# A graph-network kernel: order of its edge counts in PSUM and SBUF, and order of the work at its beginning

### Which function is being tuned?

```python
h = relu(layernorm(x))
coeff = w_comp[etype]                                   # (E, 4)
msg = sum_b coeff[:, b] * (h[src] @ weight[b]) * edge_weight
x = x + relu(segment_sum(msg, dst) + bias)
h = relu(layernorm(x))
def sage(x, W_l, b_l, W_r):
    mean = segment_sum(x[src], dst) / max(count(dst), 1)
    return mean @ W_l + b_l + x @ W_r
h = relu(sage(h, W1_l, b1, W1_r))
x = x + sage(h, W2_l, b2, W2_r)
```

### What was edited?

Three parts.

- The counts of a window lie in PSUM ordered by source block, then node, as their fp8 tile has them; the index row `iota_q` to which VectorE compares is filled to match. ScalarE's copy thus writes runs of 8 adjacent bytes, where it wrote single bytes 64 apart.
- A window's comparisons are issued in turn (row, column, row, column, row, column) in place of three rows and then three columns.
- The beginning is reordered: normalization moves ahead of the keys, over 128 partitions in two halves, its squares are taken on ScalarE, the table is stored between two sign passes, and the seven gathers of key rows move behind the first two groups of the table's gathers.

```diff
-            pool.iota(iota_w_i[:, :], [[1, WCOL]], base=0, channel_multiplier=0).then_inc(pool_consts, 1)
+            pool.iota(iota_w_i[:, :], [[1, NBLK], [NBLK, WD]], base=0, channel_multiplier=0).then_inc(pool_consts, 1)
 ...
-                        act.activation(a_half[:, s // HW, :, (s % HW) * WD:(s % HW + 1) * WD].rearrange("p b d -> p d b"),
-                                       win.rearrange("p (d b) -> p d b", b=NBLK), ACT.Copy, saturate=True)
+                        act.activation(a_half[:, s // HW, :, (s % HW) * WD:(s % HW + 1) * WD],
+                                       win.rearrange("p (b d) -> p b d", d=WD), ACT.Copy, saturate=True)
 ...
                 for v in range(WVIS):
                     dve.tensor_scalar(row_hot[:, j, v, :], iota_l[:, :], keys[:, 2 * u + j, v, 1:2], None,
                                       ALU.is_equal)
-                if j == 0:
-                    dve.wait_ge(key_rel_ready, it * U + (u + 1))
-                b = bass.ds(dve.snap(blk, min_val=0, max_val=NBLK - 2), 1)
-                for v in range(WVIS):
+                    if (j, v) == (0, 0):
+                        dve.wait_ge(key_rel_ready, it * U + (u + 1))
 ...
                     ins = dve.tensor_scalar(col_hot[:, j, v, :], iota_q[:, :], key_rel[:, u % 2, j, v:v + 1], None,
                                             ALU.is_equal)
```

The beginning on GpSimd, ScalarE and VectorE (`KEYS_AFTER` is 2, `U` is 8):

```diff
 # GpSimd
-            pool.wait_ge(tile_cnt_ready, 1)
-            pool.wait_ge(keys_stored, 16)
-            for c in range(WC):
-                pool.indirect_dma_start(key_rows[:, c, :], None, keys_dram, ...).then_inc(key_rows_in, 16)
-            pool.wait_ge(table_stored, 16)
+            pool.wait_ge(table_stored, 32)
             pool.wait_ge(tiles_stored, 32)
-            gathers(0, idx_ready)
+            for u in range(KEYS_AFTER):
+                gather_group(0, idx_ready, 0, u)
+            pool.wait_ge(tile_cnt_ready, 1)
+            pool.wait_ge(keys_stored, 16)
+            for c in range(WC):
+                pool.indirect_dma_start(key_rows[:, c, :], None, keys_dram, ...).then_inc(key_rows_in, 16)
+            for u in range(KEYS_AFTER, U):
+                gather_group(0, idx_ready, 0, u)
+            with pool.Fori(1, STEPS) as it:
+                for u in range(U):
+                    gather_group(0, idx_ready, it, u)
 # ScalarE
+            for h in range(2):
+                js = slice(h * XH, min(NBLK, (h + 1) * XH))
+                act.wait_ge(mid_ready, h + 1)
+                act.activation(xc[:, js, :], norm_mid[:, js, :], ACT.Square).then_inc(squared, 1)
 ...
             for c in range(WC):
-                if c == WC - 2:
-                    act.wait_ge(var_ready, 1)
-                    act.activation(stat[0:XP, 3, :], stat[0:XP, 2, :], ACT.Sqrt).then_inc(std_ready, 1)
+                if c == 3:
+                    act.wait_ge(table_rows_ready, 1)
+                    act.dma_start(tables[0][0:P * XN, :].rearrange("(p j) d -> p j d", p=P),
+                                  xc[:, 0:XN, :]).then_inc(table_stored, 16)
+                    act.dma_start(tables[0][P * XN:N, :], xc[0:XREST, XN, :]).then_inc(table_stored, 16)
 ...
             act.wait_ge(table_rows_ready, 1)
-            act.dma_start(tables[0].rearrange("(p j) d -> p j d", p=XP), xc[0:XP, :, :]).then_inc(table_stored, 16)
 # VectorE: new order
+            # thresholds; mean and x - mean (two halves); tiles_ready; keys; sums of squares; table rows; meta
```

More of the change, by code:

```diff
@@ L53, in gnn_kernel @@
     XMAX = -(-N // WIN)
-    XP = 125
-    XN = N // XP
+    XN = N // P
+    XREST = N - XN * P
+    KEYS_AFTER = 2
+    XH = (XN + 2) // 2
     ST = U * TPG
@@ L75, in gnn_kernel @@
     HROW = 112
-    assert XP * XN == N and NR * TPG == P and D == 64 and WP * WC == NW and NW * WD == NBLK * P
+    assert XN + 1 == NBLK and 0 < XREST < P and NR * TPG == P and D == 64 and WP * WC == NW and NW * WD == NBLK * P
     assert CH * HDST == 512 and TRIPS * NBUF == FULLC and RESTH > 0
@@ L178, in gnn_kernel @@
         iota_w_i = arena_coef[:, 3 * TALL + NW:3 * TALL + NW + WCOL].bitcast(i32)
+        iota_l_i = arena_coef[:, 3 * TALL + NW + WCOL:3 * TALL + NW + WCOL + P].bitcast(i32)
         tile_high = arena_win[:, NW:NW + TALL]
@@ L181, in gnn_kernel @@
         rows_flat = rows[:, :, :, :].rearrange("p u t d -> p (u t d)")
-        blk_of_i = rows_flat[:, 2 * P:2 * P + TALL].bitcast(i32)
+        blk_of_i = arena_cols[:, 0:TALL].bitcast(i32)
         tiles_t = rows_flat[0:BLK, 0:2 * P].rearrange("p (k t) -> p k t", k=2)
         key_rows = arena_rows[0:WP, 0:WC * SUB * 2].rearrange("p (c f) -> p c f", f=SUB * 2)
-        norm_mid = arena_rows[0:XP, 0:XN * D].rearrange("p (j d) -> p j d", d=D)
+        norm_mid = arena_rows[:, 0:NBLK * D].rearrange("p (j d) -> p j d", d=D)
         xb = arena_rows[:, 0:NBLK * D].rearrange("p (b d) -> p b d", d=D)
@@ L202, in gnn_kernel @@
             "p (b c) -> p b c", c=H3W)
-        node_rows_a = sb("node_rows_a", [P, XN, D], f32)
-        xa = node_rows_a[0:XP, :, :]
+        node_rows_a = sb("node_rows_a", [P, XN + 2, D], f32)
+        xa = node_rows_a[:, 0:NBLK, :]
         g_rows = node_rows_a[:, 0:NBLK, :]
@@ L209, in gnn_kernel @@
             "p (k t) -> p k t", k=2)
-        xc = sb("xc", [P, XN, D], f32)
+        xc = sb("xc", [P, NBLK, D], f32)
         right1 = xc[:, 0:NBLK, 0:HID]
@@ L233, in gnn_kernel @@
         nodes_i = sb("nodes_i", [1, STEPS - 2], i32)
-        stat = sb("stat", [P, 4, XN], f32)
+        stat = sb("stat", [P, 4, NBLK], f32)
         recip_cnt = sb("recip_cnt", [P, NBLK], f32)
@@ L257, in gnn_kernel @@
         s_xa = sem("s_xa")
+        mid_ready = sem("mid_ready")
+        squared = sem("squared")
         s_comp = sem("s_comp")
@@ L370, in gnn_kernel @@
         BUF2 = [(FULLC - n) % NBUF for n in range(NBUF)]
-        POOL_CONSTS = 17
+        POOL_CONSTS = 18
         def late_from(c):
@@ L384, in _ @@
             for dram, tile, s in ((dst, dst_rows, s_dst), (src, src_rows, s_src), (weight_e, wgt_rows, s_wgt)):
+                if s is s_wgt:
+                    sp.wait_ge(s_src, 48)
                 sp.dma_start(tile[:, 0:full, :],
@@ L404, in load_types @@
                                  rows_t[:, t, :, :].to_broadcast([NR, U, SUB])).then_inc(types_loaded, 16)
-            sp.wait_ge(types_stored, 32)
-            load_types(0)
             sp.wait_ge(tiles_ready, 1)
@@ L423, in _ @@
             sp.dma_start(base_bc[:, :], meta_dram[0:1, :].to_broadcast([P, GALL])).then_inc(meta_back, 16)
+            sp.wait_ge(types_stored, 32)
+            load_types(0)
             sp.wait_ge(table_rows_ready, 1)
@@ L548, in _ @@
             pool.iota(wbase_i[:, :], [[WCOL, NW]], base=0, channel_multiplier=0).then_inc(pool_consts, 1)
-            pool.iota(iota_w_i[:, :], [[1, WCOL]], base=0, channel_multiplier=0).then_inc(pool_consts, 1)
+            pool.iota(iota_l_i[:, :], [[1, P]], base=0, channel_multiplier=0).then_inc(pool_consts, 1)
+            pool.iota(iota_w_i[:, :], [[1, NBLK], [NBLK, WD]], base=0, channel_multiplier=0).then_inc(pool_consts, 1)
             pool.memset(ident[:, :], 0.0).then_inc(pool_consts, 1)
             pool.memset(from_parts[:, :], 0.0).then_inc(pool_consts, 1)
-            pool.wait_ge(pool_consts, 13)
+            pool.wait_ge(pool_consts, 14)
             pool.affine_select(out=ident[:, :], in_=ident[:, :], compare_op=ALU.not_equal, fill=1.0, base=0,
@@ L589, in gathers @@
                         gather_group(k, ready, it, u)
-            gathers(0, idx_ready)
+            for u in range(KEYS_AFTER):
[3 more added lines that the diff above has]
+            for c in range(WC):
+                pool.indirect_dma_start(
+                    key_rows[:, c, :], None, keys_dram,
+                    bass.IndirectOffsetOnAxis(ap=tile_cnt_i[0:WP, c:c + 1].bitcast(u32), axis=0),
+                ).then_inc(key_rows_in, 16)
+            for u in range(KEYS_AFTER, U):
[3 more added lines that the diff above has]
+                    gather_group(0, idx_ready, it, u)
             pool.wait_ge(fault_known, 1)
@@ L595, in _ @@
                 for k in (1, 2):
-                    pool.wait_ge(table_stored, 32 * k + 16)
+                    pool.wait_ge(table_stored, 32 * k + 32)
                     gathers(k, idx_ready_sage)
@@ L601, in _ @@
         def _(act):
-            act.dma_start(xa, x.rearrange("(p j) d -> p j d", p=XP)).then_inc(s_xa, 16)
+            act.dma_start(xa[:, 0:XN, :], x[0:P * XN, :].rearrange("(p j) d -> p j d", p=P)).then_inc(s_xa, 16)
             act.wait_ge(s_pad, 4)
+            act.dma_start(xa[0:XREST, XN, :], x[P * XN:N, :]).then_inc(s_xa, 16)
             for t in range(TPG):
@@ L618, in _, with copy_cols @@
             act.sem_inc(early_read, 1)
-            for n in range(8):
+            act.wait_ge(pool_consts, POOL_CONSTS)
+            act.activation(stat[:, 3, 0:1], eps[:, 0:1], ACT.Sqrt)
+            def copy_cols(n):
```

(49 more changed lines are left out.)

### What does the profiler show before the change?

How to read it: one execution, slowest core, us unless ns; L and a number is a source line. 1 busy time by engine, 2 the same in 40 slices (tenths; PEclk the granted TensorE clock), 3 DMA queues, 4 the chain that set the end, 5 groups by cost and what they waited for, 6 DMA issues and landing times.

```text
span 2388.9 us, 64765 instructions
## 1 busy us (share of the span) xinstructions
PE 1735.7 (73%) x16490; PEld 1134.1 (47%) x16491; DVE 1573.6 (66%) x7261; ACT 1871.9 (78%) x3221; POOL 1554.6 (65%) x1598
## 2 busy tenths in 40 slices
PE   1377777777767676777767777777777777769999
PEld 1244444444444444444444444444444444456665
DVE  6677677777777777777777777777777777733200
ACT  3389989898989899898989898999989898921000
POOL 1777777777777777777777777777777777700000
PEclk8566676676676767676676666767667676669999
DMA  5322232323222222322222222222232323358284
GB/s 146 102 61 61 60 67 59 68 59 68 59 59 67 59 60 59 67 59 68 60 67 59 64 62 60 63 62 61 60 68 59 67 60 68 58 138 305 74 297 166
DMA packets 301458, 196.20 MB, mean 82 GB/s; under 512 B 182769, under 2 KB 247705, under 8 KB 300925
## 3 DMA queue, kind: packets, MB, share of 16 engines
q1 hardware_dynamic: 242679, 136.61, 20.1%
q0 software_dynamic: 50512, 52.28, 11.8%
q10 hardware_dynamic: 8000, 5.00, 0.7%
HBM read 145.31 MB, written 49.20 MB: 81 GB/s over the span
## 4 chain that ended last, share of the span: by engine, by line
PE 53%; issue 16%; DVE 12%; ACT 11%; DVEq 4%; DMA 1%; SPq 1%; ACTq 1%; POOL 0%; POOLq 0%
PE ps L1323 21%; PE ps L1373 12%; PE ps L1451 9%; ACT arena_win L705 9%; PE ps L1340 8%; DVE arena_win L1046 4%; DVE arena_win L1032 2%; PE ps L1349 2%; DVEq L1069 1%; DVEq L1068 1%; DVE wts L943 1%; ACT edge_rows_f L667 1%; PE ps L1461 1%; PE ps L1363 1%; PE ps L1484 1%
## 5 line engine op out<-in xcount | busy, mean ns | idle before, releaser
L581 POOL DMA_INDIRECT rows<-table,idx x1568 | 1536.6, 980 | 483.4 <-issue 462.4
L702 ACT ACTIVATE edge_rows_f<-ps 128x392 fp8e4<-128x392 f32 x784 | 1477.9, 1885 | 209.9 <-PE ps L1323 180.5
L1323 PE MATMUL ps<-arena_win 128*128 128x392 bf16 x2352 | 752.3, 446 | 415.5 <-ACT arena_win L705 328.0
L1032 DVE TENSOR_SCALAR arena_win<-iota_l,keys 128x128 bf16<-128x128 f16 x2352 | 473.0, 283 | 311.7 <-PE ps L1323 308.6
L1046 DVE TENSOR_SCALAR arena_win<-iota_q,key_rel 128x392 bf16<-128x392 f16 x2352 | 660.1, 324 | 0.0
L705 ACT ACTIVATE arena_win<-ps,neg_exact 128x392 bf16<-128x392 f32 x784 | 651.1, 830 | 0.0
L1323 PEld LDWEIGHTS ps<-arena_win 128*128 128x128 bf16 x2352 | 206.5, 116 | 640.7 <-ACT arena_win L705 439.3
L1340 PEld LDWEIGHTS ps<-wts,rows 128*64 128x64 f32 x6272 | 303.6, 187 | 198.3 <-issue 194.1
L1373 PEld LDWEIGHTS ps<-edge_rows_f,arena_rows 128*97 128x97 bf16 x4802 | 348.9, 165 | 33.3 <-issue 16.9
L1340 PE MATMUL ps<-wts,rows 128*64 128x48 f32 x6272 | 360.8, 276 | 0.0
L1373 PE MATMUL ps<-edge_rows_f,arena_rows 128*97 128x64 fp8e4 x4802 | 341.8, 239 | 0.0
(11 more groups left out here) (175 smaller groups left out, 1126.4 us busy)
## 6 DMA issues: line engine op xcount, KB each, us to landing
a_dram<-edge_rows_f SPq DMA_DIRECT2D x101, 392.0 KB
types<-types_dram SPq DMA_DIRECT2D x204, 128.0 KB
rows<-table,idx POOLq DMA_INDIRECT x1568
keys<-keys_dram SPq DMA_DIRECT2D x784, 3.0 KB
arena_cols<-a_dram SPq DMA_DIRECT2D x4, 3136.0 KB, 10.4
acc<-a_dram SPq DMA_DIRECT2D x4, 3136.0 KB, 10.7
arena_coef<-a_dram SPq DMA_DIRECT2D x4, 3136.0 KB, 10.6
early_dram<-edge_rows_f SPq DMA_DIRECT2D x101, 28.0 KB
```

The source lines that it names most:

```text
L581: pool.indirect_dma_start(rows[:, u, t, :], None, tables[k], bass.IndirectOffsetOnAxis(ap=idx[:, u, t:t + 1].bitcast(u32), axis=0),).then_ ...
L702: act.activation(a_half[:, s // HW, :, (s % HW) * WD:(s % HW + 1) * WD].rearrange("p b d -> p d b"), win.rearrange("p (d b) -> p d b", b=N ...
L1032: dve.tensor_scalar(row_hot[:, j, v, :], iota_l[:, :], keys[:, 2 * u + j, v, 1:2], None, ALU.is_equal)
L1323: ins = pe.matmul(ps[:, 3 + j, 0:WCOL], row_hot[:, j, v, :], col_hot[:, j, v, :], start=v == 0, stop=v == WVIS - 1)
```

### How long did it take before?

| what | value |
|---|---|
| median of 3 runs (lowest, highest) | 2389.19 us (2381.44, 2393.1) |
| the profiled execution's own time | 2391.1 us |
| its span | 2388.9 us |
| PE busy | 1735.7 us (73%) |
| DVE busy | 1573.6 us (66%) |
| ACT busy | 1871.9 us (78%) |
| POOL busy | 1554.6 us (65%) |
| mean granted TensorE clock | 0.71 of full speed |
| mean DMA rate | 82 GB/s |

### What was expected?

The prediction took ScalarE's copy, holding TensorE back, and GpSimd's equally full gather stream to bound the loop. 2389 - 7 - 10 + 10 + 2 gave 2384 us; likeliest was 2382, as lengthened gathers may become rarer, range 2362 to 2398.

### What happened to the run time?

Change in run time: -1.1%.

| kernel | median, us | lowest, highest | ratio to before, 95% interval |
|---|---|---|---|
| before | 2385.32 | 2381.06, 2393.1 | |
| changed | 2361.74 | 2359.45, 2362.57 | 0.9888 (0.9867 to 0.9908) |

The change takes 24 us off, 1.1%. The profiled execution of the changed kernel took 2362.15 us, with a span of 2360.3 us; ACT is busy for 987.7 us of it (42%, before 1871.9 us), POOL for 1550.3 us (66%, as before).

What follows compares the result with a forecast made beforehand.

Steps and rivals of the forecast that it cites:

- a sum of four terms: Whole kernel: 2389, less 7 at the end, less 10 and plus 10 at the beginning, plus 2 for indices, gives 2384 us.
- the likelier one of those that change the time: Whole kernel: faster by over 0.5%, chance 0.36, against slower by over 0.5%, 0.11; within 0.5% had 0.53.
- predicted +2: New beginning as a whole: -10 for the store, +10 for key gathers, +2 for waits for indices.
- The faster copy gives only a little, since the gathers cannot be overtaken: Loop's end: TensorE speeds up but cannot pass the gathers; of 9.8 us about 3 stay, so about -7 us.
- The first step: ScalarE's count copy, 1.885 us a window: writing runs of bytes should shorten it and let TensorE go faster.
- Comparisons in turn have no price of their own.: VectorE's comparisons in the loop: issuing them in turn changes the time by nothing.
- +10 for the key gathers: Beginning: seven key gathers move into GpSimd's full stream at 1.25 to 1.6 us each, +10 us.
- The first term: Beginning, table's store: some 5 us earlier and about 5 us shorter without key gathers beside it, -10 us.
- The wait for indices: Windows start later, near 111 us; GpSimd, at most 8 groups ahead, may wait some 2 us, +2.
- The way to the other side: Beginning: late key rows delay first windows 20 us beyond what the stream hides, GpSimd stands still; about 2405 us.

### Why was the prediction right or wrong?

The prediction was 2382 us with a range of 2362 to 2398, from a sum of four terms; the kernel takes 2361.74 us, 24 us less than before and 0.3 us under that range. The way it went was the likelier one of those that change the time, but the size was wrong, and so were the terms. Put in one after another, the new order in PSUM with its copy made the kernel 10.4 us slower (predicted -7), the comparisons in turn 21.7 us faster (predicted 0), and the new beginning another 12.6 us faster (predicted +2). That the total came near the range's lower end is luck: errors of +17, -22 and -15 us partly cancel.

**The main cause.** GpSimd's stream of gathers bounds the changed kernel, and it starts 26.3 us sooner, of which the gathers of key rows that moved into it take 9.9 back. That is 16.4 of the 28.6 us between the two profiled spans; 3 more come from the gathers (978 ns each, not 980), 3.9 from a last product that follows sooner behind the last gather, and 5.2 from behind it. The comparisons in turn hardly show in this sum, as they make good what the new order costs: grouped again, the gathers take 990 ns each and the whole gain is gone. Before, two things bounded the loop at the same pace of about 41 us a step: ScalarE with TensorE behind it (TensorE waited 328 us for ScalarE), and GpSimd's stream of 1568 gathers, which never paused for more than 0.32 us. The new order in PSUM removes the first bound, which alone gains nothing; the gain comes from what the other two parts do to the gathers, the bound that is left. With the new order and the comparisons in turn, at the old beginning, the kernel took 2374.3 us; with the new beginning as well 2361.7. With the new order alone it took 2396.1, and the changed kernel with only the comparisons grouped again 2386.0, so comparisons in turn are worth 22 to 24 us once the copy is fast, and the new beginning 12.6 us with them and 10.1 without. That the gathers are the bound is shown directly: with 96 of them left out the changed kernel took 2244.2 us, 117.6 less, 1.22 us for each. TensorE's clock does not make the 24 us between the changed kernel and the one with the comparisons grouped: its mean granted clock was 0.74 in both profiled runs.

**The faster copy gives only a little, since the gathers cannot be overtaken (predicted -7 us).** The first step was right and shown: the copy fell from 1885 to 496 ns, and TensorE now waits 203 us for gathered rows. The price was wrong in sign. The new order alone made the kernel 10 us slower, since the mean gather grew from 980 to 991 ns and the last one started 18.0 us later, while the rest behind it became 8.4 us shorter. The prediction took the gathers' pace as fixed, and it is not: with the new order alone 105 of them start in the first 0.15 us of three column comparisons in a row, where they take 1.33 us on average, against 64 before. Why the fast copy brings more of them there stays open.

**"Comparisons in turn have no price of their own."** This is the step that failed worst. A gather that starts while VectorE runs three column comparisons in a row (each 128x392, fp16 to bf16) takes up to 1.58 us instead of 0.94; with row and column in turn the longest took 1.28 us, from 300 to 1300 us of the changed kernel. On the changed kernel this is 978 against 990 ns a gather, 18.5 us at the last gather's start, and 24.3 us in the end. The lengthened gathers stood in the profile before (mean 980, median 944 ns), and the prediction spoke of them, but did not look at what VectorE did meanwhile. The Trainium skill (SBUF — State Buffer, Who interferes with whom) says that VectorE in a two-port mode and GpSimd hold a shared pair of ports by an exclusive lock, and that GpSimd's making of DMA descriptors can starve under it. The long gathers beside column comparisons agree; that gathers which start beside three row comparisons of 128 elements are hardly longer (about 15 ns) does not follow from it. No run shows which mode the comparisons ran in, or that the ports are what the gathers waited for.

The same part has the opposite sign with the slow copy: alone, it made the kernel before 13 us slower (2398.4 us), although it brought the mean gather down to 969 ns. There the gathers do not set the end (the last product starts 28 us after the last gather, against 6 in the changed kernel). What costs the 13 us stays open. With the old order put back into the changed kernel it took 2401.9 us, so the new order is worth 40 us beside the two other parts and -10 us alone.

**The beginning (predicted -10 for the table's store, +10 for the key gathers, +2 for waits for indices).** The seven gathers of key rows, moved into GpSimd's stream, did cost 9.9 us of it. The first term was mis-sized: the first gather started at 47.8 us, not 74.1, which is 26.3 us and not 10. The store was issued 16.6 us sooner (predicted 5), and the first gather came 9.7 us sooner behind it (predicted 5, for want of the key gathers beside it). Of the 26.3 us, 14 come with the spreading of two transfers over the DMA engines: with the load of x and the store of the table cut from 125 into 112 and 13 partitions, beside the fast copy and with the order of the work left alone, the first gather started at 59.9 us instead of 74.0. The table's packets then took 6.3 us where they took 15.5, with the key gathers still beside them, so these had not slowed the store. The prediction had not seen that the load of x over 125 partitions held up the load of the destinations in the first 22 us (they are cast at 11.6 us now), nor why 1.6 MB of table took 17.7 us. The other 12 us are with the reordered work: 7.9 us by an earlier store, and 4.2 as the first gather no longer stands behind the key gathers, which with the cut transfers ended at 59.6 us. The wait for indices did not come: the windows' first matmul started at 93.5 us, not near 111, and every gather but the first follows the one before after about 0.3 us.

**The way to the other side** (late key rows, GpSimd standing still, 2405 us) did not come about: the key rows were there by 71 us, and GpSimd did not pause.

### What carries over to other kernels?

Where two engines bound a loop at the same pace, relieving one may be worth nothing by itself, and may cost (10 us here): run the relief together with what speeds up the other. Where a stream of indirect DMAs from GpSimd is the bound, compare the mean with the median of its instructions and look in the timeline at what VectorE runs beside the long ones; here breaking up runs of three comparisons was worth 22 to 24 us, and a copy four times as fast nothing by itself. Try it only where the gathers are the bound: with the slow copy it cost 13 us. Look at how many partitions a large transfer has: 112 and 13 in place of 125 brought the store of 1.6 MB from 15.5 to 6.3 us.

### What did the runs show of the hardware that was not expected?

- ScalarE's copy of 128x392 fp32 from PSUM to fp8 takes 1885 ns when it writes single bytes 64 apart, and 496 ns when it writes runs of 8. The sum over the same bank behind it (`accum_out`, 128x392 to bf16) went from 830 to 584 ns as well, in every kernel with the fast copy, with no change of its own.
- A gather of 128 rows takes GpSimd 0.94 us, and the next follows after 0.30 us at the soonest: 1.24 us each at best, and 1.28 to 1.30 us on average in these kernels.
- The packets of the same 1.6 MB store take 15.5 us from 125 partitions, 6.3 us from 112 and 13, and 5.7 us from 128 with a rest of 106 rows.
- Beside runs of three 128x392 comparisons of VectorE a gather takes up to 0.64 us more; with the new order alone 69 of the 73 gathers over 1.35 us start in the first 0.15 us of such a run. With these comparisons one at a time between shorter ones it takes 0.33 us more at most (300 to 1300 us of the changed kernel).
